# Groups of sixteen strided tokens, and one square transpose, in the second mix layer's attention

### What is the reference?

```python
qkv = qkv.reshape(B, S, H, 3 * D)              # H = 8 heads, D = 64
q, k, v = jnp.split(qkv, 3, axis=-1)
q, k = jax.nn.sigmoid(q), jax.nn.sigmoid(k)
...                                            # sums i, o_hat, i_hat over tokens
vw = v * jax.nn.softmax(o_hat, axis=1)
kv = jnp.einsum('bshd,bshe->bsde', k, vw)      # per token s, summed over its heads
r = jnp.einsum('bshd,bsde->bshe', q / i, kv) * jax.nn.sigmoid(i_hat)
values = r.reshape(B, S, E)
return values @ W_out.T + b_out
```

### What was edited?

A group becomes sixteen tokens that lie 79 apart (g, g+79, ...), which makes 128 (head, token) pairs and 79 groups, with the tokens padded from 1250 to 1264. `kv` keeps heads and tokens in plain order, and a group is every 79th column of the flat buffer, for keys, values and queries alike. Keys and values are transposed together, 128 by 128, and VectorE copies the half that holds the values. Four groups make a batch (20 batches). Padding columns are set to zero by two memsets.

```diff
-GROUP = 10
+GROUP = 16
-GROUPS = N // GROUP
-BATCH = 5
+GROUPS = -(-N // GROUP)
+BATCH = 4
+NP = GROUP * GROUPS
...
-                kv = adj[:, 0:H * N].rearrange("p (g h s) -> p g h s", g=GROUPS, h=H)
+                kv_flat, qi_flat = adj[:, 0:H * NP], qi[:]
+                kv = kv_flat.rearrange("p (h n) -> p h n", h=H)
+                def group(flat, g):
+                    return flat[:, g:H * NP:GROUPS]
...
+                        V.memset(kv[:, :, N:NP], 0.0)
+                        V.memset(qi_h[:, :, N:NP], 0.0)
...
-                                nc.tensor.matmul(bank[0:GW, n % 2, j * GW:(j + 1) * GW],
-                                                 kv[0:HD, g].rearrange("p h s -> p (h s)"), qi_h[0:HD, :, tok],
-                                                 start=True, stop=True)
-                                ins = nc.tensor.transpose(bank[0:GW, 2 + n % 2, j * HD:(j + 1) * HD],
-                                                          kv[HD:P, g].rearrange("p h s -> p (h s)"), ident[HD:P, HD:P])
+                                nc.tensor.matmul(bank[:, n % 2, j * GW:(j + 1) * GW], group(kv_flat[0:HD], g),
+                                                 group(qi_flat[0:HD], g), start=True, stop=True)
+                                ins = nc.tensor.transpose(bank[:, 2 + n % 2, j * P:(j + 1) * P], group(kv_flat, g), ident[:])
...
                                 ins = nc.tensor.matmul(bank[0:HD, 4 + n % 2, j * GW:(j + 1) * GW],
-                                                       vg_sb[0:GW, n % 2, j * HD:(j + 1) * HD],
-                                                       pm_sb[0:GW, n % 2, j * GW:(j + 1) * GW], start=True, stop=True)
+                                                       vg_sb[:, n % 2, j * HD:(j + 1) * HD],
+                                                       pm_sb[:, n % 2, j * GW:(j + 1) * GW], start=True, stop=True)
...
-                            nc.vector.tensor_copy(vg_sb[0:GW, n % 2], bank[0:GW, 2 + n % 2, 0:BATCH * HD]).then_inc(s_vgc, 1)
+                            nc.vector.tensor_copy(vg_sb[:, n % 2, 0:k * HD].rearrange("p (j e) -> p j e", e=HD),
+                                                  bank[:, 2 + n % 2, 0:k * P].rearrange("p (j e) -> p j e", e=P)[:, :, HD:P]).then_inc(s_vgc, 1)
```

More of the change, by code:

```diff
@@ L1028, in build @@
         with ExitStack() as layer1:
-            qi = sb("qi", [P, H * N], scope=layer1)
-            qi_h = qi[:].rearrange("p (h n) -> p h n", h=H)
+            qi = sb("qi", [P, H * NP], scope=layer1)
+            qi_h = qi[:].rearrange("p (h n) -> p h n", n=NP)
             wqkv1 = qi[:, 0:KB * 3 * D].rearrange("p (b n) -> p b n", b=KB)
@@ L1039, in build @@
             xw_hi = place1("xw_hi", [P, NT, D], 0, F32R)
-            r_c = place1("r_c", [P, KB, N], 0)
+            r_c = place1("r_c", [P, KB, NP], 0)
             with ExitStack() as scope:
@@ L1199, in build @@
                 qk = sb("qk", [P, H, N], scope=scope)
-                kv = adj[:, 0:H * N].rearrange("p (g h s) -> p g h s", g=GROUPS, h=H)
+                kv_flat, qi_flat = adj[:, 0:H * NP], qi[:]
+                kv = kv_flat.rearrange("p (h n) -> p h n", h=H)
+                def group(flat, g):
+                    return flat[:, g:H * NP:GROUPS]
                 free = xn_c[:].rearrange("p b n -> p (b n)")
-                pm_sb = free[:, 0:2 * BATCH * GW].rearrange("p (q n) -> p q n", q=2)
+                pm_sb = free[:, 0:2 * BATCH * P].rearrange("p (q n) -> p q n", q=2)
                 H2, NC = 2 * H, len(CHUNKS)
@@ L1215, in build @@
                 nmax, norm = (sb(n, [H2, 1], scope=scope) for n in ("nmax", "norm"))
-                vg_sb = sb("vg_sb", [P, 2, BATCH * HD], scope=scope)
+                vg_sb = free[:, 2 * BATCH * P:2 * BATCH * (P + HD)].rearrange("p (q n) -> p q n", q=2)
                 swap = sb("swap", [P, P], scope=scope)
@@ L1234, in by5 @@
                     return a.rearrange("p (c n) -> p c n", c=NC5)
-                def by_group(a):
-                    return a.rearrange("p (g s) -> p g s", s=GROUP)
                 with nc.Block() as block:
@@ L1338, in v_bias @@
                                 rows = slice(c * HD, (c + 1) * HD)
-                                V.tensor_scalar(kv[HD:P, :, 2 * m + c].rearrange("p (c g) s -> p c g s", c=NC5),
-                                                head_chunks(m % 2)[rows].rearrange("p c (g s) -> p c g s", s=GROUP),
+                                V.tensor_scalar(by5(kv[HD:P, 2 * m + c, 0:N]), head_chunks(m % 2)[rows],
                                                 bias_c[rows, H + m:H + m + 1], None, ALU.add).then_inc(s_vcp, 1)
@@ L1402, in _, with groups_of @@
                             V.tensor_tensor(by5(qi_h[0:HD, h, 0:N]), by5(qi_h[0:HD, h, 0:N]), head_chunks(h % 2)[0:HD], ALU.mult)
-                            V.tensor_tensor(kv[0:HD, :, h].rearrange("p (c g) s -> p c g s", c=NC5),
-                                            head_chunks(h % 2)[HD:P].rearrange("p c (g s) -> p c g s", s=GROUP),
-                                            qk[HD:P, h].rearrange("p (c g s) -> p c g s", c=NC5, s=GROUP), ALU.mult).then_inc(s_kt, 1)
+                            V.tensor_tensor(by5(kv[0:HD, h, 0:N]), head_chunks(h % 2)[HD:P], by5(qk[HD:P, h]),
+                                            ALU.mult).then_inc(s_kt, 1)
                         dve.wait_ge(s_kt, H)
                 with nc.Block() as block:
-                    NB = GROUPS // BATCH
+                    NB = -(-GROUPS // BATCH)
                     norm_rows = adj[0:TP, 0:HALF * D].rearrange("p (t d) -> p t d", t=HALF)
-                    def score_bank(q):
-                        return bank[0:GW, q, 0:BATCH * GW].rearrange("p (j n) -> p j n", n=GW)
+                    def groups_of(n):
+                        return range(n * BATCH, min(GROUPS, (n + 1) * BATCH))
                     @block.tensor
@@ L1421, in scores @@
                                 pe.wait_ge(s_vgc, n - 1)
-                            for j in range(BATCH):
-                                g = n * BATCH + j
-                                tok = slice(g * GROUP, (g + 1) * GROUP)
-                                nc.tensor.matmul(bank[0:GW, n % 2, j * GW:(j + 1) * GW],
-                                                 kv[0:HD, g].rearrange("p h s -> p (h s)"), qi_h[0:HD, :, tok],
-                                                 start=True, stop=True)
-                                ins = nc.tensor.transpose(bank[0:GW, 2 + n % 2, j * HD:(j + 1) * HD],
-                                                          kv[HD:P, g].rearrange("p h s -> p (h s)"), ident[HD:P, HD:P])
+                            for j, g in enumerate(groups_of(n)):
+                                nc.tensor.matmul(bank[:, n % 2, j * GW:(j + 1) * GW], group(kv_flat[0:HD], g),
+                                                 group(qi_flat[0:HD], g), start=True, stop=True)
+                                ins = nc.tensor.transpose(bank[:, 2 + n % 2, j * P:(j + 1) * P], group(kv_flat, g), ident[:])
                             ins.then_inc(s_pm, 1)
@@ L1467, in _, with turned_values @@
                             norm_turn(pe, 3, i, norm_rows)
[L1469 to L1474, removed]
+                    def turned_values(n, par):
+                        k = len(groups_of(n))
+                        a = bank[0:HD, 4 + n % 2, 0:k * GW].rearrange("p (j b c s) -> p c b s j", j=k, b=KB, c=2)
+                        cols = r_c[par * HD:(par + 1) * HD].rearrange("p b (s g) -> p b s g", g=GROUPS)
+                        return cols[:, :, :, n * BATCH:n * BATCH + k], a[:, par]
                     @block.vector
                     def _(dve):
-                        mask4 = tokmask[0:GW, 0:GW].unsqueeze(1).to_broadcast([GW, BATCH, GW])
                         for n in range(NB):
@@ L1482, in _ @@
                                 dve.wait_ge(s_r, n - 1)
-                            nc.vector.tensor_tensor(pm_sb[0:GW, n % 2].rearrange("p (j n) -> p j n", n=GW), score_bank(n % 2), mask4,
+                            k = len(groups_of(n))
+                            mask = tokmask[:].unsqueeze(1).to_broadcast([P, k, P])
+                            nc.vector.tensor_tensor(pm_sb[:, n % 2, 0:k * GW].rearrange("p (j n) -> p j n", n=GW),
+                                                    bank[:, n % 2, 0:k * GW].rearrange("p (j n) -> p j n", n=GW), mask,
                                                     ALU.mult).then_inc(s_pmc, 1)
-                            nc.vector.tensor_copy(vg_sb[0:GW, n % 2], bank[0:GW, 2 + n % 2, 0:BATCH * HD]).then_inc(s_vgc, 1)
+                            nc.vector.tensor_copy(vg_sb[:, n % 2, 0:k * HD].rearrange("p (j e) -> p j e", e=HD),
+                                                  bank[:, 2 + n % 2, 0:k * P].rearrange("p (j e) -> p j e", e=P)[:, :, HD:P]).then_inc(s_vgc, 1)
                         chain = Chain(dve, dve_n)
@@ L1500, in _ @@
```

(4 more changed lines are left out.)

### What does the profiler show before the change?

One profiled execution on the slowest core, in us unless ns is written; L12 is line 12 of the kernel. 1 busy time (PEld: TensorE's weight loads), 2 busy tenths in 40 slices (PEclk: granted clock), 3 DMA queues, 4 the chain that ended last, 5 costly groups with the idle time before them and its releaser, 6 DMA issues. The chain is left out here.

```text
span 1419.2 us, 19588 instructions
## 1 busy us (share of the span) xinstructions
PE 1195.9 (84%) x7284; PEld 902.9 (64%) x7284; DVE 627.7 (44%) x1461; ACT 248.1 (17%) x512; POOL 172.1 (12%) x153
## 2 busy tenths in 40 slices
PE   1599999899999940899999999259999997799928
PEld 0478878686344420799998988224778853588416
DVE  2657667502544350354454444372510253733454
ACT  1211010211200010342322333113011001022030
POOL 0000000130000006233123332330000000000000
PEclk9999999999999975899999999769999987555969
DMA  6400000210000035444144234450000000000012
GB/s 226 201 0 1 0 1 0 69 67 1 0 0 0 0 126 145 156 170 166 35 170 166 97 111 160 133 178 35 2 1 0 1 0 0 1 1 2 0 38 73
DMA packets 39199, 89.91 MB, mean 63 GB/s; under 512 B 10154, under 2 KB 11002, under 8 KB 37988
## 3 DMA queue, kind: packets, MB, share of 16 engines
q1 hardware_dynamic: 23172, 52.05, 10.3%
q0 software_dynamic: 15968, 37.05, 8.0%
HBM read 65.63 MB, written 23.41 MB: 63 GB/s over the span
## 5 line engine op out<-in xcount | busy, mean ns | idle before, releaser
L966 PEld LDWEIGHTS bank<-slot_c,w_sb 128*128 128x128 f32 x1536 | 177.0, 194 | 3.0 <-DVE slot_c L1005 1.2
L966 PE MATMUL bank<-slot_c,w_sb 128*128 128x128 f32 x1536 | 177.3, 277 | 0.8 <-DVE slot_c L1005 0.8
L475 PE MATMUL bank<-onehot_dst,onehot_src 125*125 125x125 bf16 x1960 | 129.3, 227 | 0.0
L475 PEld LDWEIGHTS bank<-onehot_dst,onehot_src 125*125 125x125 bf16 x1960 | 128.3, 141 | 0.7
L427 DVE TENSOR_SCALAR onehot_src<-iota,edge_c 125x1250 bf16<-125x1250 f16 x196 | 107.3, 547 | 43.4 <-PE bank L475 27.2
L910 POOL TENSOR_TENSOR w_lo<-w_sb,w_hi 128x512 fp32r<-128x512 f32 x64 | 79.9, 1282 | 218.1 <-ACT w_hi L984 218.1
L996 ACT ACTIVATE hid<-bank,b_sb 128x128 f32<-128x128 f32 x192 | 70.6, 368 | 201.7 <-PE bank L966 201.5
L1015 DVE CAST hid_hi<-hid 128x128 fp32r<-128x128 f32 x192 | 63.0, 328 | 53.7 <-ACT hid L996 53.7
L975 PE MATMUL bank<-w_hi,hid_hi 128*128 128x512 f32 x192 | 77.2, 402 | 0.0
L975 PE MATMUL bank<-w_lo,hid_hi 128*128 128x512 f32 x192 | 75.1, 391 | 0.0
L975 PE MATMUL bank<-w_hi,hid_lo 128*128 128x512 f32 x192 | 74.8, 389 | 0.0
(11 more groups left out here) (288 smaller groups left out, 1962.5 us busy)
## 6 DMA issues: line engine op xcount, KB each, us to landing
w_sb<-in_L_ffn_w POOLq DMA_DIRECT2D x12, 2048.0 KB, 11.2
w_sb<-in_L_ffn_w SPq DMA_DIRECT2D x4, 2048.0 KB, 10.5
slots_x<-zeros SPq DMA_DIRECT2D x7, 1024.0 KB, 15.3
slot_r<-slots_x SPq DMA_DIRECT2D x25, 256.0 KB, 2.8
slots_y<-y_sb SPq DMA_DIRECT2D x24, 256.0 KB, 2.0
qi<-in_L_mix_W_qkv SPq DMA_DIRECT2D x1, 3072.0 KB, 12.5
x_res<-in_x SPq DMA_DIRECT2D x2, 1250.0 KB
out_x<-x_res SPq DMA_DIRECT2D x10, 250.0 KB
```

Of the source, the lines that this page charges most:

```text
L475: ins = nc.tensor.matmul(bank[0:TP, s // 4, (s % 4) * P:(s % 4) * P + TP], onehot_src[:, j, s * TP:(s + 1) * TP], onehot_dst[:, j], start= ...
L966: ins = nc.tensor.matmul(hid_p[:, f % 4], w1_sb[:, q, b, f * P:(f + 1) * P], slot_c[:, b], start=b == 0, stop=b == KB - 1)
```

### What were the times without the change?

| what | value |
|---|---|
| time, median of 3 runs | 1422.72 us (1418.77 to 1424.95) |
| span of the profiled execution | 1419.2 us |
| TensorE matmul busy, whole span | 1195.9 us (84%) |
| TensorE busy from 1235.40 to 1310.60 us, the loop over batches | 75.13 us, granted clock 0.50 |
| VectorE, one batch: mask (L1483) and copy (L1485) | 570 ns and 477 ns, 25 each |
| ScalarE, one batch: two copies (L1501, L1502) | 320 ns and 318 ns, 25 each |

### What was expected?

TensorE was taken to bound the loop: 76 - 52 us at full clock is 24 us less, some 3 us lost before the rise and 3 regained afterwards, giving about 1399 us; 1391 to 1439 us 8 times in 10.

### Faster or slower?

Run time went up by 3.7%.

The kernel became slower: 1475.18 us (1470.11 to 1479.17, 4 runs) against 1421.91 us, a ratio of 1.0374 with a 95% interval of 1.0343 to 1.0406. That is 53 us, and the loop over batches holds them all. From its first score to the first output product it lasts 130.9 us (1239.30 to 1370.24) where it lasted 77.2 us (1235.47 to 1312.68), 53.7 us more.

What follows compares the result with a forecast made beforehand.

Steps and rivals of the forecast that it cites:

- handoffs: Loop, between batches: 0.36 us in each of 25 batches before, 9 of some 76 us; 20 after the change.
- five instructions in a row: Each group after the change: transpose no longer beside the scores, five instructions of 0.213 us at the same clock.
- 91 us for the loop: Loop at unchanged clock: 79 x 5 x 0.213 = 84 us, with 20 handoffs 91 us, 15 us more than before.
- worst case of 1438 us: Loop: clock stays at 0.50 because scores still fill 64 rows, serial transposes make it 1438 us; slower 0.34.
- The forecast of 1399 us: Whole kernel: clock rises within the first batches, somewhat likelier than not, giving about 1399 us.
- the forecast gain: Loop at full clock, 52 instead of 76 us: 24 us less; some 3 us lost before the rise, 3 regained after.
- At full clock an instruction of this size takes 0.115 us: Loop's products at full clock: 177.3/1536 = 0.115 us each, so 45 us and 7 us of handoffs.
- strided reads under 1 us: Loop's reads: strided reads, the memsets and VectorE's plain-order writes taken as under 1 us.
- TensorE bounds the loop: Loop over batches: TensorE busy without a gap at 0.50 of its clock, so the batches' matmuls set the time.

### Why was the prediction wrong?

**The main cause.** The kernel got 53 us slower because the square transpose no longer runs beside the scores but between them, and uses 128 rows where they use 64. Each group now turns from one to the other and back, and that costs 0.53 us in each of 79 groups, some 42 of the 53 us; the transposes' own time is another 16.8, and fewer, shorter handoffs between batches give 6 back. With the scores alone widened to 128 rows, which changes what they compute, in the same order and at the same clock of 0.50, a group fell from 1.17 to 0.66 us. With a batch's scores put ahead of its transposes a batch fell from 6.59 to 5.10 us at that clock, and the kernel to 1420.3 us. With the transpose alone put back to 64 rows it took 1423.3 us (one timing), about as before the change (1421.9).

**The step that failed first** was the price of a group: "five instructions in a row" at 0.213 us, and beside them only a handoff for each batch, which made 91 us for the loop at a clock of 0.50. The price of one instruction is right where nothing turns: value products follow each other by 0.213 us. But the turns in each group were put at nothing, and the loop took 130.9 us. The trace from before showed no price for them. The 0.36 us a batch that the prediction called handoffs (0.40 by the trace), between 64-row scores and 80-row values, need no turn to explain them: with all products at 128 rows the step from a batch's last transpose to its values still took 0.33 us at 0.50, against 0.35 us with 64-row scores put ahead of the transposes, and the step from values to the next scores 0.20 us at 1.00 in both. The Trainium skill (TensorEngine Tiling (Array Packing), Key Properties) says that changing the tiling mode drains TensorE. By that rule the time would go where the row count changes, and the trace agrees: with each batch's scores ahead of its transposes, 0.33 us at full clock from the last 64-row score to the first transpose's start, where two scores follow each other by 0.23 us, and a transpose follows a score widened to 128 rows by 0.23 us too. The prediction should have carried it as the rival that decides; its worst case of 1438 us was the serial transposes without the turns.

**The clock.** The forecast of 1399 us needed the clock to rise in the first batches, which the prediction held somewhat likelier than not. It stayed at 0.50 until some 4 us into the output products. It did rise 6 to 9 us into the loop in the two ways of taking the turns out of the groups: with each batch's scores ahead of its transposes, after stretches of one form each, and with all products at 128 rows. With turns in every group it stayed low even with contiguous reads. It also stayed low without such turns when 64-row transposes ran beside the 64-row scores, so their absence is not enough, and why the clock stays is open. Nor did the rise alone bring the forecast gain: with each batch's scores first and the clock at 1.00 from the third batch the kernel took 1420.3 us, no faster than before the change. No run here had the turns at full clock, so how much of the 53 us a higher clock would have saved is not shown.

**"At full clock an instruction of this size takes 0.115 us", and strided reads under 1 us.** Both were wrong for the scores. The price came from products with contiguous weights. At full clock a score product with weights 79 columns apart took 0.230 us, as at 0.50, and with neighbouring columns for weights and moving columns 0.112 us; the kernel with each batch's scores first went from 1420.3 to 1401.8 us by that. At 0.50 the strides were only 3.7 us of the loop. The Trainium skill (SBUF — State Buffer, Door 1: The DMA port swizzle) says that SBUF is read in lines of 16 bytes and that each access that crosses to a new line pays; the columns here lie 316 bytes apart. The trace agrees for the score weights, 322 against 188 ns at full clock; the transposes' weights, as far apart, loaded in 198 ns against 179 contiguous at 0.50, so the price differs much by the kind of product.

**What held.** TensorE bounds the loop, and VectorE and ScalarE have room: VectorE waited 104 us for it. The transpose lost its place beside the scores, 16.8 us. With the turns made once a batch and with neighbouring columns in the scores, the clock rose and 1401.8 us came out, near the forecast of 1399; but the change as made had neither, and with neighbouring columns the scores pair the wrong tokens.

### What carries over to other kernels?

Before joining a half-height operation with another into a full one, look at what runs beside it: an operation on the other 64 rows was free here, and the full-height one stood in line and made the engine turn twice a group. Keep products of one row count together, a batch at a time. And price an instruction from rows with the same layout of its weights: strided scores followed each other by 0.230 us against 0.214 contiguous at half clock, and by 0.230 against 0.112 at full clock.

### What did the runs show of the hardware?

- A turn between 64-row float32 products and a 128-row transpose and back cost 0.53 us at a clock of 0.50, of which strided reads were 0.04 to 0.05 us. With all products at 128 rows a group took 0.66 us instead of 1.17.
- With weights of 64 x 128 float32, 316 bytes apart, a load took 322 ns and products came one in 0.230 us at either clock. The transposes of one instruction, with weights as far apart, followed each other by 0.123 us at full clock.
- TensorE shown as busy without a gap for 130 us ran at 0.50 all the while, and the same products in another order ran at 1.00 from the third batch on.
